# Nine dense tiles among the source tiles, transposes first in TensorE's step, update tiles among the last dense tiles

### What is the reference?

```python
x = x + l0(relu(layernorm(x)));  out = x + l1(relu(layernorm(x)))
# l0
u = segment_sum(h[src], dst, N) + segment_sum(e_ij, dst, N)
o = relu(u @ W1 + b1) @ W2 + b2 + h
o = layernorm(o) * gamma + beta
# l1
messages = silu(concat(nodes[src], edge_features) @ mw1 + mb1)
aggregated = segment_sum(messages, dst, N)
o = nodes + silu(concat(nodes, aggregated) @ uw1 + ub1) @ uw2 + ub2
```

### What does the change do?

The first part takes 23 tiles instead of 28: nine dense tiles spread among the 14 source tiles, five dense tiles more at the end, 84 tiles as before. TensorE transposes the source tile's h and e ahead of its other work of the step, into PSUM tensors 1 and 3 by turns, and e has four input buffers and four places for its stored transpose. Message tiles start at step 59, update tiles at step 79. Update tiles use PSUM tensors 1 and 3 and buffers of the message path alone; their result is stored to a scratch in HBM, loaded again by GpSimd's queue into one of four tiles, and scattered, each tile as soon as the dense stores up to its last key have landed. That count is worked out in the setup. The last step is 99 instead of 107.

```diff
+BETWEEN = 9
 
 SRC, DST, DENSE = "src", "dst", "dense"
 
 
 def plan(n_edge_groups, n_dense_groups):
 
-    first = [SRC, DENSE] * n_edge_groups
+    between = BETWEEN
+    first = []
+    for n in range(n_edge_groups):
+        first.append(SRC)
+        first += [DENSE] * ((n + 1) * between // n_edge_groups - n * between // n_edge_groups)
     gap = [DENSE] * 4
     second = [DST, DENSE] * n_edge_groups
-    rest = [DENSE] * (n_dense_groups - 2 * n_edge_groups - 4)
+    rest = [DENSE] * (n_dense_groups - between - n_edge_groups - 4)
     kinds = first + gap + second + rest
-    loops = []
-    upd = len(kinds) + 6
-    return kinds, loops, len(first), len(first + gap + second) + 4, upd
+    msg = len(first + gap + second) + 4
+    return kinds, [], len(first), msg, msg + n_edge_groups + 6
...
-    TICKS = UPD0 + NG + 4
+    TICKS = max(UPD0 + NG + 7, NQ + 9)
...
-        E = tiles("e_in", 2)
+        E = tiles("e_in", 4)
...
+        PSV = [PS[1], PS[3]]
-        MQ = [E[0], E[1], *tiles("msg_eT", 2)]
+        MQ = E
...
-        UZ = X
-        US, UY = HT, Y
-        UPS = [(PS[1], PS[3]), (PS[0], PS[2])]
+        UZ = MH
+        US, UY = [HD[:, 0, :], HD[:, 1, :]], MQ[0:2]
+        UYS = [MQ[2][:], MQ[3][:], as_tiles(HD[:, 2, :]), as_tiles(HD[:, 3, :])]
...
+        def update_store(sp, t):
+            i, n, there = update(t, 4)
+            if there:
+                sp.wait_ge(uy_done, i + 1)
+                sp.dma_start(group_rows(uy_d, i * GR), UY[n % 2][:]).then_inc(uy_stored[n % 2], 16)
+
         def update_vector(dve, t):
-            i, n, there = update(t, 2)
+            i, n, there = update(t, 3)
             if there:
                 dve.wait_ge(uy_mm, i + 1)
-                dve.wait_ge(uz_in[n % 4], ring_of(t, 4, 2) * 16)
+                dve.wait_ge(uz_in[n % 4], ring_of(t, 4, 3) * 16)
                 if n >= 2:
-                    dve.wait_ge(scattered[n % 2], t.at(lambda q: 16 * G * ((q - UPD0) // 2), 2))
+                    dve.wait_ge(uy_stored[n % 2], 16 * (n // 2))
                 else:
-                    for k in range(2):
-                        dve.wait_ge(y_stored[k], 16 * (ND // 2))
-                dve.tensor_tensor(flat(UY[n % 2]), UPS[n % 2][1][:, 0:GR], flat(UZ[n % 4]), ALU.add).then_inc(uy_done, 1)
+                    dve.wait_ge(mm_done, NG)
+                dve.tensor_tensor(flat(UY[n % 2]), PS[3][:, 0:GR], flat(UZ[n % 4]), ALU.add).then_inc(uy_done, 1)
 
         def update_act(act, t):
             i, n, there = update(t, 1)
@@ -441,62 +464,70 @@
                 if n >= 2:
                     act.wait_ge(uy_mm, i - 1)
                 else:
-                    act.wait_ge(u_done, ND)
-                act.activation(flat(US[n % 2]), UPS[n % 2][0][:, 0:GR], ACT.Silu, bias=UB[:, 0:1], scale=1.0).then_inc(usilu_done, 1)
-
-        def update_pe(pe, t):
+                    act.wait_ge(mm_done, NG)
+                act.activation(US[n % 2], PS[1][:, 0:GR], ACT.Silu, bias=UB[:, 0:1], scale=1.0).then_inc(usilu_done, 1)
+
+        def update_product(pe, t):
             i, n, there = update(t, 1)
             if there:
                 if n == 0:
                     pe.wait_ge(mh_done, NG)
-                    pe.wait_ge(msg_done, NG)
-                elif n == 1:
-                    pe.wait_ge(silu_done, ND)
                 else:
-                    pe.wait_ge(usilu_done, i - 1)
+                    pe.wait_ge(usilu_done, i)
                 pe.wait_ge(ua_in[n % 4], ring_of(t, 4, 1) * 16)
                 pe.wait_ge(uh_in[n % 4], ring_of(t, 4, 1) * 16)
                 for lo, hi in HALVES:
-                    pe.matmul(UPS[n % 2][0][:, lo:hi], UW[:, 0, :], UHT[n % 4][:, lo:hi], start=True, stop=False)
-                    ins = pe.matmul(UPS[n % 2][0][:, lo:hi], UW[:, 1, :], UA[n % 4][:, lo:hi], start=False, stop=True)
+                    pe.matmul(PS[1][:, lo:hi], UW[:, 0, :], UHT[n % 4][:, lo:hi], start=True, stop=False)
+                    ins = pe.matmul(PS[1][:, lo:hi], UW[:, 1, :], UA[n % 4][:, lo:hi], start=False, stop=True)
                 ins.then_inc(um_done, 1)
+
+        def update_output(pe, t):
             i, n, there = update(t, 2)
             if there:
-                ps = UPS[n % 2][1]
-                if n == 1:
-                    pe.wait_ge(y_done, ND)
-                if n >= 2:
-                    pe.wait_ge(uy_done, i - 1)
-                bias(pe, ps, 1)
+                if n == 0:
+                    pe.wait_ge(msg_done, NG)
+                else:
+                    pe.wait_ge(uy_done, i)
+                bias(pe, PS[3], 1)
                 for u in range(G):
-                    pe.matmul(ps[:, u * P:(u + 1) * P], UHT[n % 4][:, u * P:(u + 1) * P], ID[:], is_transpose=True,
+                    pe.matmul(PS[3][:, u * P:(u + 1) * P], UHT[n % 4][:, u * P:(u + 1) * P], ID[:], is_transpose=True,
                               start=False, stop=False, skip_group_check=True)
                 pe.wait_ge(usilu_done, i + 1)
                 for u in range(G):
-                    ins = pe.matmul(ps[:, u * P:(u + 1) * P], US[n % 2][:, u, :], U2[:],
+                    ins = pe.matmul(PS[3][:, u * P:(u + 1) * P], US[n % 2][:, u * P:(u + 1) * P], U2[:],
                                     start=False, stop=True, skip_group_check=True)
                 ins.then_inc(uy_mm, 1)
 
         def update_pool(pool, t, last_node):
-            i, n, there = update(t, 3)
+            i, n, there = update(t, 5)
+            if there:
+                if n == 0:
+                    for k in range(4):
+                        pool.wait_ge(over[k], 16 * G * ((NG - k + 3) // 4))
+                        pool.wait_ge(msum_stored[k], 16 * ((NG - k + 3) // 4))
+                    pool.wait_ge(need_done, 1)
+                    pool.wait_ge(mm_done, NG)
+                if n >= 4:
+                    pool.wait_ge(scattered[n % 4], 16 * G * (n // 4))
+                pool.wait_ge(uy_stored[n % 2], 16 * (n // 2 + 1))
+                pool.dma_start(UYS[n % 4], group_rows(uy_d, i * GR)).then_inc(uy_loaded[n % 4], 16)
+            i, n, there = update(t, 6)
             if not there:
                 return
-            if n == 0:
-                for k in range(4):
-                    pool.wait_ge(over[k], 16 * G * ((NG - k + 3) // 4))
-                for k in range(2):
-                    pool.wait_ge(y_stored[k], 16 * (ND // 2))
             if n >= 2:
-                pool.wait_ge(scattered[n % 2], t.at(lambda q: 16 * G * ((q - UPD0) // 2), 3))
+                pool.wait_ge(scattered[(n - 2) % 4], 16 * G * ((n - 2) // 4 + 1))
             pool.tensor_copy(IX[n % 2][:], LIX[:, bass.ds(i * G, G)]).then_inc(ui_done, 1)
+            needed = pool.value_load(NEED[0:1, n:n + 1], min_val=16, max_val=16 * (ND // 2))
+            for k in range(2):
+                pool.wait_ge(y_stored[k], needed)
             pool.wait_ge(ui_done, i + 1)
-            pool.wait_ge(uy_done, i + 1)
+            pool.wait_ge(uy_loaded[n % 4], ring4(n))
             take_waits(pool)
             for u in range(G):
                 pool.indirect_dma_start(
                     out=out, out_offset=bass.IndirectOffsetOnAxis(ap=IX[n % 2][:, u:u + 1], axis=0),
-                    in_=UY[n % 2][:, u, :], in_offset=None,
-                    bounds_check=last_node, oob_is_err=False).then_inc(scattered[n % 2], 16)
+                    in_=UYS[n % 4][:, u, :], in_offset=None,
+                    bounds_check=last_node, oob_is_err=False).then_inc(scattered[n % 4], 16)
 
...
+            dve.tensor_scalar(tmp, key, float(N - 1), None, ALU.min).then_inc(last_done, 1)
+            dve.wait_ge(last_done, 1)
+            dve.tensor_reduce(out=NEEDF[:], in_=tmp.rearrange("p (i t) -> p i t", t=G), axis=AX_X, op=ALU.max).then_inc(last_done, 1)
+            dve.wait_ge(last_t, 1)
+            dve.tensor_reduce(out=LAST[:], in_=PS[2][0:NG, 0:P], axis=AX_X, op=ALU.max).then_inc(last_done, 1)
+            dve.wait_ge(last_t, 2)
+            dve.tensor_scalar(NEED[:], PS[2][0:1, 512:512 + NG], 0.5 / GR, (0.5 * (ND * GR - N)) / GR + 1.05, ALU.mult, ALU.add).then_inc(last_done, 1)
+            dve.wait_ge(last_done, 4)
+            dve.tensor_scalar(NEED[:], NEED[:], float(ND // 2), 16.0, ALU.min, ALU.mult).then_inc(need_done, 1)
 
...
+                update_store(sp, t)
...
                     act.wait_ge(et_done, t.at(lambda q: number(q) + 1))
-                    if n >= 2:
-                        act.wait_ge(et_stored[n % 2], t.at(lambda q: ring(q) - 16))
-                    act.copy(HD[:, n % 2, :], PS[1][:, 0:GR]).then_inc(et_out, 1)
+                    if n >= 4:
+                        act.wait_ge(et_stored[n % 4], ring4(n) - 16)
+                    act.copy(HD[:, n % 4, :], PSV[n % 2][:, 0:GR]).then_inc(et_out, 1)
...
+                if is_kind(s - 1, SRC):
+                    n = number(s - 1)
+                    pe.wait_ge(et_out, t.at(lambda q: number(q) + 1, 1))
```

(94 more changed lines are left out.)

### What did one profiled run look like?

How to read it: one execution, slowest core, us unless ns; L and a number is a source line. 1 busy time by engine, 2 the same in 40 slices (tenths; PEclk the granted TensorE clock), 3 DMA queues, 4 the chain that set the end, 5 groups by cost and what they waited for, 6 DMA issues and landing times. The chain is left out here.

```text
span 1296.2 us, 14130 instructions
## 1 busy us (share of the span) xinstructions
PE 830.9 (64%) x3726; PEld 528.7 (41%) x3726; DVE 986.7 (76%) x2420; ACT 853.2 (66%) x1948; POOL 722.4 (56%) x794
## 2 busy tenths in 40 slices
PE   1114444434424599899899985388878787889750
PEld 1112222322222356656566563244544544556440
DVE  4698776687787998889999999999999999511110
ACT  1377666555676898789999998778877867511100
POOL 5787656556530476577777750086777300027775
PEclk9997665676666699999999996678998987989975
DMA  5464545444343332234353433465776631176510
GB/s 159 116 172 128 142 131 151 140 146 128 128 142 113 108 113 81 102 130 168 106 188 111 153 114 128 157 208 188 250 264 222 232 142 43 73 276 209 179 61 31
DMA packets 74478, 188.99 MB, mean 146 GB/s; under 512 B 19981, under 2 KB 22918, under 8 KB 74396
## 3 DMA queue, kind: packets, MB, share of 16 engines
q1 hardware_dynamic: 55580, 168.57, 37.9%
q0 software_dynamic: 18816, 19.51, 5.7%
HBM read 104.12 MB, written 90.22 MB: 150 GB/s over the span
## 5 line engine op out<-in xcount | busy, mean ns | idle before, releaser
L881 ACT ACTIVATE work<-x_in,minus_mean_rstd,rstd 128x128 f32<-128x128 f32 x588 | 234.9, 481 | 157.5 <-DVE minus_mean_rstd L1168 157.4
L801 POOL DMA_INDIRECT x_in<-in_x,gather_index x196 | 221.9, 1132 | 59.3 <-issue 59.3
L954 ACT ACTIVATE h<-x,minus_mean_rstd,rstd 128x128 f32<-128x128 f32 x588 | 234.6, 483 | 0.0
L902 ACT ACTIVATE work<-work,minus_mean_rstd,rstd 128x128 f32<-128x128 f32 x588 | 234.2, 481 | 0.0
L1087 PE MATMUL ps<-h1T,UW 128*128 128x512 f32 x224 | 131.5, 722 | 114.2 <-DVE h1T L1258 114.2
L1046 PE MATMUL ps<-ident,h 128*128 128x128 f32 x392 | 65.6, 318 | 203.6 <-ACT h L954 203.1
L272 DVE BATCH_NORM_STATS2 stats<-x_in 128x6 f32<-128x256 f32 x336 | 141.2, 424 | 13.5 <-DMA x_in<-in_x,gather_index 13.4
L853 POOL DMA_INDIRECT msg_h<-h_dst_scratch,gather_index x98 | 125.3, 1279 | 28.2 <-issue 27.6
L1046 PEld LDWEIGHTS ps<-ident,h 128*128 128x128 f32 x392 | 53.2, 164 | 208.8 <-ACT h L954 208.8
L834 POOL DMA_INDIRECT map_value<-slot_of_node_scratch,map_index x98 | 114.2, 1166 | 33.0 <-issue 33.0
L818 POOL DMA_INDIRECT slot_of_node_scratch<-map_value,map_index x98 | 115.9, 1182 | 27.8 <-issue 27.8
(11 more groups left out here) (121 smaller groups left out, 1574.9 us busy)
## 6 DMA issues: line engine op xcount, KB each, us to landing
x_in<-in_x SPq DMA_DIRECT2D x56, 448.0 KB, 5.0
out<-y SPq DMA_DIRECT2D x56, 448.0 KB, 4.8
same_key_row<-same_key_scratch SPq DMA_DIRECT2D x22, 448.0 KB, 5.5
sumT_scratch<-sumT SPq DMA_DIRECT2D x22, 448.0 KB, 4.2
uT<-sumT_scratch SPq DMA_DIRECT2D x22, 448.0 KB, 5.1
e_in<-in_e SPq DMA_DIRECT2D x14, 448.0 KB, 3.4
eT_scratch<-hidden SPq DMA_DIRECT2D x14, 448.0 KB, 2.6
vT_scratch<-vT SPq DMA_DIRECT2D x14, 448.0 KB, 3.4
```

Of the source, the lines that this page charges most:

```text
L801: pool.indirect_dma_start(out=X[(s + 3) % 4][:, u, :], out_offset=None, in_=x, in_offset=bass.IndirectOffsetOnAxis(ap=IX[n % 2][:, u:u + 1 ...
L881: ins = act.activation(W[s % 4][:, u, :], X[s % 4][:, u, :], ACT.Relu, bias=nb[:, 0, u:u + 1], scale=rs[:, 0, u:u + 1])
L902: ins = act.activation(W[(s - 2) % 4][:, u, :], W[(s - 2) % 4][:, u, :], ACT.Identity, bias=nb[:, 1, u:u + 1], scale=rs[:, 1, u:u + 1])
L954: ins = act.activation(H1[q % 2][:, u, :], Z[q % 4][:, u, :], ACT.Relu, bias=nb[:, 2, u:u + 1], scale=rs[:, 2, u:u + 1])
```

### What were the times without the change?

| | us |
|---|---|
| median of runs | 1297.31 |
| profiled execution, its own time / span | 1297.97 / 1296.2 |
| PE / DVE / ACT / POOL busy in the span | 830.9 / 986.7 / 853.2 / 722.4 |
| 40 to 430 us (about the source stretch): PE / DVE / ACT / POOL busy of 390 | 147.5 / 297.5 / 249.4 / 217.9 |
| 480 to 880 us: PE / DVE / ACT / POOL busy of 400 | 330.3 / 371.4 / 346.8 / 243.8 |
| 1000 to 1166 us: the same of 166 | 136.0 / 118.5 / 99.5 / 24.6 |
| 1166 to 1296 us (update tiles): the same of 130 | 72.3 / 13.1 / 10.1 / 92.9 |
| granted clock of TensorE, 40 to 430 / 1000 to 1166 / 1166 to 1296 | 0.69 / 0.89 / 0.77 |
| VectorE, one step to the next (start of x_beta), two late dense tiles | 1067.98 to 1078.42 |
| VectorE, the same over two steps in the source stretch, three starts | 243.12, 263.78, 274.02 |
| VectorE, last dense y / steady pitch of update y in the end | 1137.18 / 9.3 |

### What happened to the run time?

Run time went down by 3.6%.

| | before | after |
|---|---|---|
| median | 1297.31 us when predicted, 1298.01 us (1296.16 to 1298.94) beside the run after | 1250.85 us (1249.32 to 1251.65) |
| ratio, 95% interval | | 0.9637 (0.962 to 0.9654) |
| span of the profiled execution | 1296.2 us | 1249.4 us |
| x_beta of the first tile | 27.3 | 36.8 |
| x_beta of the first tile behind the source stretch (tile 28, after: 23) | 420.6 | 344.9 |

Tiles are counted from 0.

The account below looks back on a forecast made before the run. GpSimd was to limit the source stretch, TensorE the shared steps from step 80. 1297 less 51 (source stretch, net of moved dense tiles) less 58 (end) plus 8 (setup, message sums) gave 1196 us, 1160 to 1238 in 8 of 10.

Parts of the forecast that it names:

- The source stretch takes about 414 us before and 308 after, 106 gained: Source stretch: 28 steps at 29.6 us a pair become 23, without the scan's wait for transposes; 106 us less.
- GpSimd then limits: Source stretch after the change: GpSimd's gathers, map writes and copies take 21.3 us a source tile; VectorE needs some 257 us.
- Setup adds 4 us: Start of the kernel: the added setup on VectorE costs 4 us.
- Five tiles move behind at 10.9 us each, message sums ahead of step 80 add 4: 59 us: Behind the source stretch: five dense tiles cost 55 us, message sums wholly ahead of step 80 another 4.
- Shared steps take 13.8 us, eleven of them 152 us, the last update tiles 21 us: From step 80: dense step (7.8 us) and update tile (6.0) share TensorE, 152 us; the last update tiles add 21.
- After that, memory, two scatter tiles and their landing: 35 us, as the scatters hide under the shared steps: End: last result's way through memory, two 9.4 us scatters and landing, about 35 us; other scatters hide under 13.8 us steps.
- The wait for dense stores should rarely bite: Update scatters: they seldom wait for dense stores, as skewed keys put only the last tiles near the end.
- TensorE at half clock in the shared steps: Strongest way to slower: shared steps take 24 us instead of 13.8, eleven give 1308 us; chance of slower 0.04.

### Why was the prediction wrong?

The direction and the two places of the gain were right; the size was not: 1196 us and at most 1238 were forecast, 1250.85 came.

The change gained in two places. Putting the transposes at the head of TensorE's step took most of the scan's wait away: with fourteen dense tiles among the source tiles and transposes first the kernel took 1257.8 us, with transposes last 1306.9. Running the update tiles beside the dense ones gave GpSimd an early start on its fourteen tiles of scatters: with the update tiles behind the dense ones the kernel took 1301.7 us, after the change 1250.9. Of these 51 us the new way of the results through scratch costs 24 (183.4 us from the last dense y to the end without the overlap, 159.0 in the kernel before). The third part, nine instead of fourteen dense tiles among the source tiles, is worth only 7 us (1257.8 against 1250.9): it costs 37.6 us up to the start of x_beta of the last dense tile (an early operation of VectorE on a tile) and gives 44 back behind it.

**The gain is half of the forecast for two reasons. After the last update y GpSimd works off scatters for 63.1 us, the other engines idle, where 35 were forecast: 28 us. And the source stretch before the change took 393 us and not 414: 21 us.** Point by point:

- *The source stretch takes about 414 us before and 308 after, 106 gained.* After it took 308.1 us (36.8 to 344.9), as forecast. But before it took 393.3 us (27.3 to 420.6): I had taken 29.6 us a pair of steps, and the starts of x_beta give 28.1. This term was 21 us too large, and it could be read. That GpSimd then limits holds for most of the stretch: with six of the seven map writes of a source tile left out it ended 26 us earlier. The 308 itself is in part luck. GpSimd needed 22.5 us a source tile (314.7 us for fourteen, 11.7 to 326.4) where 21.3 were forecast; 25 us of that lay ahead of the first x_beta, and the last 75 us of the stretch go at VectorE's pace.
- *Setup adds 4 us.* The first x_beta came 9.5 us later. Only 1.9 us are the new setup instructions; the rest is that the second tile is now a source tile, whose gather VectorE waits for (7.5 us). With fourteen dense tiles, where the second tile is a dense one, the first x_beta came only 2.4 us later than before. 5.5 us missed.
- *Five tiles move behind at 10.9 us each, message sums ahead of step 80 add 4: 59 us.* From the end of the source stretch to the x_beta of tile 79, with which step 80 begins, the way grew by 63.3 us (607.3 to 670.6). 4 us missed. The net of both stretches at tile 79 is 12.4 us gained where 43 were forecast.
- *Shared steps take 13.8 us, eleven of them 152 us, the last update tiles 21 us.* They took 13.4 us at full clock, and the last update y came 170.8 us after tile 79's x_beta, against 173 forecast. The sum is right, its parts less so: the last five tiles, 29.8 us and not 21, came at 6.0 us each.
- *After that, memory, two scatter tiles and their landing: 35 us, as the scatters hide under the shared steps.* **This is the step that failed at the end.** It took 63.1 us, and five tiles and not two were still to be scattered. The 63.1 us are four parts. GpSimd, working in order, had the next tile's load, and with it the wait for the next tile's store, ahead of a tile's scatters, so that under the shared steps a scatter began 22.8 us after its y. Over the last six tiles this lag grew by 20.7 us: TensorE delivered them in 41.5 us, most of them 6.0 us apart, while GpSimd took 62.1, 10.4 a tile (not 9.4). The last tile's own scatters took 8.7 us, and 10.9 us lay between the last of them and the end. With only that load moved to SyncE's queue the first part fell to 11.9 us, the others stayed (20.6, 8.7 and 10.9), and the whole took 1236.7 us. So of the 28 us missed, the order in GpSimd's queue is 11; the other 17 are the backlog that builds once TensorE delivers faster than GpSimd scatters, read from the trace.
- *The wait for dense stores should rarely bite.* It did not hold the scatters: they started 11 us sooner after their y when only the load was moved.
- *TensorE at half clock in the shared steps*, my strongest way to slower, did not come: the granted clock was 1.00 from 1100 to 1140 us, and 0.94 from 1000 to 1166.

In sum 21 + 5.5 + 4 us of missing gain before step 80, and 28 us behind the last y, less 4.5 us that the shared steps and the span of before gave back: 54 us, the difference between 101 and 47.

That GpSimd works in order agrees with the Trainium skill, "PSUM — Partial Sum Buffer", section "Engine vs sequencer instructions", which says that ScalarE's, VectorE's and GpSimd's queues are strictly first in, first out. Here the scatters of a ready tile stood behind the wait for the next tile's store, and came 11 us sooner when that wait left the queue (22.8 to 11.9 us).

### What carries over to other kernels?

When work is moved to run beside other work, follow each engine's own queue to the end: the one with the highest cost per item (here GpSimd, 10.4 us a scatter tile) sets the end from the moment the others stop holding it back: count how many items it still has when the others are through. A wait for the next item that stands ahead of this item's work costs most of a period (11 us of 13.4 here). A wait seen in the trace (6.5 us a source tile) is worth moving for, but what then limits the stretch decides what it is worth to take filler work out: when GpSimd limits it, the filler is cheap where it stands, and five dense tiles moved out of it gained 7 us in all. And a baseline stretch is measured between two marks in the trace, not scaled from one pair.

### What did the hardware show?

GpSimd's issues of indirect DMAs, 0.98 to 1.07 us as a rule, now and then take longer: after the change, of the 222 up to 400 us, 24 took 1.6 to 2.2 us and four 2.9 to 3.3. Of the scatters from 1082 us on, behind the last x_beta, none took over 1.03. After the change, in the source stretch (start, duration), each just as VectorE runs its tensor_tensor operations on x_beta and gamma (199.15 to 201.24, 209.61 to 211.69 us):

```profile
197.95 1.00 POOL L844 DMA_INDIRECT x_in<-in_x,gather_index  x1 [0.30 <-issue]
199.25 2.88 POOL L844 DMA_INDIRECT x_in<-in_x,gather_index  x1 [0.30 <-issue]
202.44 1.00 POOL L844 DMA_INDIRECT x_in<-in_x,gather_index  x1 [0.30 <-issue]
...
209.58 3.00 POOL L861 DMA_INDIRECT slot_of_node_scratch<-map_value,map_index  x1 [0.30 <-issue]
```

On the mean an issue of the source stretch took 1.15 us instead of 1.0, about 2 us more a source tile of fourteen issues, which is not little where GpSimd limits. That VectorE causes it was not tried; the times only coincide. The Trainium skill, "SBUF — State Buffer", section "SBUF: two separate sides", describes such a thing, for VectorE instructions that take a port they share with GpSimd: GpSimd can't write descriptors for its own DMAs while VectorE holds that port, and it advises to issue from SyncE or ScalarE. The one plain load that could be moved was moved, and the kernel with it in SyncE's queue is faster (1236.7 us), but what that showed is the wait in GpSimd's queue.
